# A sparse graph layer on one core: each packed word carries its own number, and the overflow tests move to the end

**Profile.** How to read it: one execution, slowest core, us unless ns; L and a number is a source line. 1 busy time by engine, 2 the same in 40 slices (tenths; PEclk the granted TensorE clock), 3 DMA queues, 4 the chain that set the end, 5 groups by cost and what they waited for, 6 DMA issues and landing times.

```text
span 403.7 us, 8147 instructions
## 1 busy us (share of the span) xinstructions
PE 220.3 (55%) x2580; PEld 187.6 (46%) x2586; DVE 244.2 (61%) x1233; ACT 118.5 (29%) x349; POOL 168.7 (42%) x180
## 2 busy tenths in 40 slices
PE   7922123255591843906705718878058695868740
PEld 3922112255491843906705608555036573647530
DVE  2010734869889899897598897774814453555330
ACT  3610121040413513505214424413511332332302
POOL 0000004728138074281570481730077777777700
PEclk9975555555585685775855857978668889896965
DMA  6999999999999999999710110300012333323210
GB/s 180 396 426 412 395 413 414 395 420 412 424 414 411 417 413 377 384 417 397 257 35 0 48 41 28 81 9 26 27 45 54 77 81 80 72 55 80 78 34 30
DMA packets 22298, 88.34 MB, mean 219 GB/s; under 512 B 4082, under 2 KB 8691, under 8 KB 14068
## 3 DMA queue, kind: packets, MB, share of 16 engines
q1 hardware_dynamic: 11700, 71.73, 44.1%
q0 software_dynamic: 4608, 9.74, 9.5%
q10 hardware_dynamic: 5952, 6.42, 4.5%
HBM read 81.46 MB, written 6.42 MB: 218 GB/s over the span
## 4 chain that ended last, share of the span: by engine, by line
DMA 28%; DVE 21%; issue 14%; POOL 14%; PE 11%; ACT 4%; SPq 4%; DVEq 1%; POOLq 0%; ACTq 0%
DMA s_ring<-adj_cols 23%; POOL s_gathered L350 13%; DMA s_gathered<-scaled_rows,s_idx 5%; DVE s_where L752 3%; SPq L323 2%; PE s_ps_att L493 2%; DVE s_top L748 2%; PE s_ps_att L551 2%; DVE s_spread L839 1%; ACT s_words_sb L588 1%; PE s_ps_words L424 1%; PE s_ps_shift L481 1%; DVE s_stats L995 1%; PE s_ps_slot L435 1%; DVE s_att L977 1%
## 5 line engine op out<-in xcount | busy, mean ns | idle before, releaser
L350 POOL DMA_INDIRECT s_gathered<-table_rows,s_idx x72 | 71.8, 997 | 165.6 <-PE s_ps_att L493 73.5
L350 POOL DMA_INDIRECT s_gathered<-scaled_rows,s_idx x72 | 69.3, 963 | 48.9 <-DMA scaled_rows<-s_scaled 27.2
L391 PE MATMUL s_ps_words<-s_pack_w,s_ring 128*128 128x8 bf16 x1024 | 33.5, 173 | 52.3 <-DMA s_ring<-adj_cols 52.0
L391 PEld LDWEIGHTS s_ps_words<-s_pack_w,s_ring 128*128 128x128 bf16 x1024 | 30.6, 103 | 54.7 <-DMA s_ring<-adj_cols 54.1
L551 PE MATMUL s_ps_att<-s_select,s_gathered 128*128 128x256 f32 (+1 forms) x144 | 32.5, 376 | 19.1 <-DMA s_gathered<-scaled_rows,s_idx 19.0
L551 PEld LDWEIGHTS s_ps_att<-s_select,s_gathered 128*128 128x128 f32 x144 | 25.9, 206 | 27.8 <-DMA s_gathered<-scaled_rows,s_idx 24.8
L493 PE MATMUL s_ps_att<-s_gathered,s_select 128*128 128x132 f32 x240 | 38.3, 332 | 1.0 <-DVE s_gathered L947 1.0
L493 PEld LDWEIGHTS s_ps_att<-s_gathered,s_select 128*128 128x128 f32 x240 | 36.8, 242 | 2.0 <-DVE s_gathered L947 2.0
L435 PE MATMUL s_ps_slot<-s_by_slot,s_select 128*128 128x64 f32 x240 | 32.1, 299 | 2.6 <-POOL s_select L311 2.6
L748 DVE MAX8 s_top<-s_words_sb 128x8 f32<-128x128 f32 x64 | 13.2, 278 | 33.2 <-ACT s_words_sb L588 27.4
L435 PEld LDWEIGHTS s_ps_slot<-s_by_slot,s_select 128*128 128x128 f32 x240 | 31.6, 216 | 2.8 <-issue 2.8
(11 more groups left out here) (153 smaller groups left out, 500.5 us busy)
## 6 DMA issues: line engine op xcount, KB each, us to landing
s_ring<-adj_cols SPq DMA_DIRECT2D x64, 1024.0 KB, 8.3
table_rows<-s_table ACTq DMA_DIRECT2D x4, 544.0 KB, 11.4
s_hidden<-x_cols SPq DMA_DIRECT2D x4, 512.0 KB, 6.0
scaled_rows<-s_scaled ACTq DMA_DIRECT2D x8, 256.0 KB, 2.3
out<-s_result ACTq DMA_DIRECT2D x8, 256.0 KB, 2.5
s_gathered<-table_rows,s_idx POOLq DMA_INDIRECT x72, 5.7
s_gathered<-scaled_rows,s_idx POOLq DMA_INDIRECT x72, 2.7
s_cst<-consts SPq DMA_DIRECT2D x1, 212.5 KB, 2.5
```

The source lines that it names most:

```text
L350: pool.indirect_dma_start(out=gathered[:, half, c, 0:width], out_offset=None, in_=source, in_offset=bass.IndirectOffsetOnAxis(ap=idx[:, ha ...
L391: ins = nc.tensor.matmul(ps_words[:, j, block:WORDS:BLOCKS], lhsT=values[:, b, j * P:(j + 1) * P, 1], rhs=pack_w[:], start=True, stop=True)
```

**Old kernel.**

- median of 3 runs: 408.07 us (405.31 to 410.42)
- profiled execution, own time: 405.46 us
- its span: 403.7 us
- VectorE busy: 244.2 us, 61%
- TensorE busy: 220.3 us, 55%
- GpSimd busy: 168.7 us, 42%
- ScalarE busy: 118.5 us, 29%
- `s_ring<-adj_cols`, 64 loads: 1024 KB each, 8.3 us from issue to landing
- `DVE MAX8 s_top<-s_words_sb` x64: 13.2 us, 278 ns each
- VectorE idle before it: 33.2 us, of which 27.4 released by `ACT s_words_sb`
- HBM read: 81.46 MB

**Reference program.**

```python
def reference(x, adj, L0_gnn_W, L0_gnn_a_l, L0_gnn_a_r, L1_gnn_W, L1_gnn_b):
    # layer 0: attention over the neighbours, 4 heads
    mask = (adj + eye) > 0
    Wh = (x @ W.T).reshape(n, HEADS, D_K)
    e = score_l[:, :, None] + score_r.T[None, :, :]
    e = where(e >= 0, e, 0.2 * e)
    alpha = softmax(where(mask[:, None, :], e, -inf), axis=2)
    x = layernorm(x + elu(einsum('nhm,mhd->nhd', alpha, Wh).reshape(n, 128)))
    # layer 1: normalised sum over the neighbours
    A2 = adj + 2.0 * eye
    dis = rsqrt(sum(A2, axis=1))
    out = relu((A2 * dis[:, None] * dis[None, :]) @ x @ W1.T + b)
    return layernorm(x + out)
```

**Modification.** The weights that pack the bits are multiplied by 256, and one matmul per two tiles first writes the word's number (0 to 255) into PSUM, on which the packing then adds; so the low eight bits of a word are its place. `find` drops `max_index`, reads the place by a bitwise and of the converted word, and builds each key from the power of two and the place. Keys of empty words fall below a bound and are cut once, after the sort. The tests for overflow are collected for all panels (`all_top`, `left_over`) and done once after the turns. ScalarE copies the words in two instructions of two tiles, and then makes four `Sign` passes with an accumulated sum, which count the words that aren't empty; these sums replace the sums of the copies. The transposed `x` and `hidden` now share the buffer of `x_sb`, so its load waits until the projection is done; `result` shares the buffer of the words. The constants grow by 256 columns.

```diff
@@ -33,6 +33,9 @@
 WORDS = N // BITS
 BWORDS = P // BITS
 LEVELS = 3
+CODE = 256
+EXPONENT = 127 + 8
+FIRST_KEY = EXPONENT * WORDS
...
@@ -63,7 +66,8 @@
 C_LOW = C_BASE + PANELS
 C_HIGH = C_LOW + BLOCKS
 
-C_ROWS = C_HIGH + BLOCKS
+C_CODE = C_HIGH + BLOCKS
+C_ROWS = C_CODE + WORDS
...
         x_sb = sb("x_sb", [P, BLOCKS, D])
+        hidden = x_sb
+        x_t = x_sb[:].rearrange("p b d -> p (b d)")
...
-        packed_sum = sb("packed_sum", [P, BLOCKS])
-        last_key = sb("last_key", [P, BLOCKS])
+        signs = sb("signs", [P, BLOCKS])
+        sign_of = sb("sign_of", [P, TILES, WORDS], BF16)
...
-        hidden = sb("hidden", [P, BLOCKS, D])
-        x_t = hidden[:].rearrange("p b d -> p (b d)")
-        top = sb("top", [P, LEVELS + 1, TILES, SLOTS])
-        where = sb("where", [P, TILES, SLOTS], U32)
-        word_key = sb("word_key", [P, TILES, SLOTS])
-        bit = sb("bit", [P, 2, TILES, SLOTS], I32)
-        key_tmp = sb("key_tmp", [P, LEVELS + 1, TILES, SLOTS])
+        top = sb("top", [P, TILES, SLOTS])
+        all_top = sb("all_top", [P, BLOCKS, SLOTS])
+        rest = sb("rest", [P, LEVELS - 1, TILES, SLOTS])
+        left_over = sb("left_over", [P, BLOCKS, SLOTS])
+        power = sb("power", [P, LEVELS, TILES, SLOTS], I32)
+        whole = sb("whole", [P, TILES, SLOTS], I32)
+        code = sb("code", [P, TILES, SLOTS], I32)
+        is_key = sb("is_key", [P, TILES, SLOTS])
         all_keys = sb("all_keys", [P, TILES, LEVELS, SLOTS])
         rest_keys = sb("rest_keys", [P, TILES, LEVELS * SLOTS])
-        keys = sb("keys", [P, TILES, SLOTS])
+        raw_keys = sb("raw_keys", [P, TILES, SLOTS])
+        keys = sb("keys", [P, BLOCKS, SLOTS])
...
-        result = sb("result", [P, 2, TILES, D])
-        bad = sb("bad", [P, 4, BLOCKS])
+        result = words_sb[:].rearrange("p j w -> p (j w)").rearrange("p (k j d) -> p k j d", k=2, j=TILES)
+        bad = sb("bad", [P, 5, BLOCKS])
...
@@ -336,6 +348,7 @@
                 sp.dma_start(x_t[:, cols], x_cols[:, cols]).then_inc(x_t_loaded[k], 16)
             for k in range(LOADS):
                 load(0, k)
+            sp.wait_ge(proj_done, BLOCKS)
             sp.dma_start(x_sb[:], x_rows.rearrange("(b p) d -> p b d", p=P)).then_inc(x_loaded, 16)
@@ -383,14 +396,17 @@
                 pe.wait_ge(adj_loaded[k], 16 * q + 16)
                 if k == 0:
 
-                    wait(pe, words_summed, TILES * q)
+                    wait(pe, words_summed, 2 * TILES * q)
+                    for h in range(TILES // 2):
+                        nc.tensor.matmul(ps_words[:, 2 * h:2 * h + 2, :].rearrange("p j w -> p (j w)"), lhsT=one_w[:],
+                                         rhs=code_w[:], start=True, stop=True, skip_group_check=True)
                 values = ring[:, k, :].bitcast(BF16).rearrange("p (b n two) -> p b n two", b=LBLOCKS, two=2)
                 for b in range(LBLOCKS):
                     block = k * LBLOCKS + b
                     for j in range(TILES):
                         ins = nc.tensor.matmul(ps_words[:, j, block:WORDS:BLOCKS],
                                                lhsT=values[:, b, j * P:(j + 1) * P, 1], rhs=pack_w[:],
-                                               start=True, stop=True)
+                                               start=False, stop=True, skip_group_check=True)
                 ins.then_inc(words_packed, 1)
...
@@ -578,15 +595,18 @@
             def words(q):
 
                 act.wait_ge(words_packed, LOADS * q + LOADS)
                 wait(act, words_taken, q)
+                for h in range(TILES // 2):
+                    nc.scalar.activation(words_sb[:, 2 * h:2 * h + 2, :], ps_words[:, 2 * h:2 * h + 2, :], ACT.Copy)\
+                        .then_inc(words_copied, 1)
                 for j in range(TILES):
-                    nc.scalar.activation(words_sb[:, j, :], ps_words[:, j, :], ACT.Copy,
-                                         accum_out=packed_sum[:, one(TILES * q + j)]).then_inc(words_summed, 1)
+                    nc.scalar.activation(sign_of[:, j, :], ps_words[:, j, :], ACT.Sign, bias=eps[:, 2:3],
+                                         accum_out=signs[:, one(TILES * q + j)]).then_inc(words_summed, 2)
 
             def distances(q, js):
...
             nc.vector.memset(eps[:, 1:2], 2.0).then_inc(set_up, 1)
+            nc.vector.memset(eps[:, 2:3], 0.5 - CODE).then_inc(set_up, 1)
...
             nc.vector.tensor_copy(pack_w[:], cst[:, C_PACK:C_PLACE]).then_inc(set_up, 1)
             nc.vector.tensor_copy(before_w[:], cst[:, C_BEFORE:C_PACK]).then_inc(set_up, 1)
+            for h in range(2):
+                nc.vector.tensor_copy(code_w[:, h * WORDS:(h + 1) * WORDS], cst[0:1, C_CODE:C_CODE + WORDS])\
+                    .then_inc(codes_ready, 1)
...
-            FIND, PLACE, INDEX, SLOT = 7 * TILES + 5 * LEVELS + 10, 4, 7, 3
+            FIND, PLACE, INDEX, SLOT = 5 * TILES + 3 * LEVELS + 8, 3, 7, 3
...
             def find(q, half):
@@ -743,75 +768,74 @@
                 mark, settle, link, taken = counter(dve, vec_find, FIND, q)
                 sides = [(j, s, words_sb[:, j, s * WORDS // 2:(s + 1) * WORDS // 2]) for j in range(TILES)
                          for s in range(2)]
-                dve.wait_ge(words_summed, TILES * q + TILES)
+                dve.wait_ge(words_copied, TILES // 2 * (q + 1))
                 gated()
-                mark(*(nc.vector.max(top[:, 0, j, 8 * s:8 * s + 8], w) for j, s, w in sides))
-                yield
-                settle()
-                gated()
-                mark(*(nc.vector.max_index(where[:, j, 8 * s:8 * s + 8], top[:, 0, j, 8 * s:8 * s + 8], w)
+                mark(*(nc.vector.max(top[:, j, 8 * s:8 * s + 8], w)
                        for j, s, w in sides))
-                exponent, power = bit[:, 0, :, :], bit[:, 1, :, :]
+                yield
+                settle()
+                dve.sem_inc(words_taken, 1)
+
+
+                v = top[:]
+                mark(nc.vector.tensor_copy(all_top[:, tiles(q), :], v),
+                     nc.vector.tensor_copy(whole[:], v),
+                     nc.vector.tensor_scalar(power[:, 0, :, :], v.bitcast(I32), 0xFF << 23, None, ALU.bitwise_and))
+                yield
+                settle()
+                mark(nc.vector.tensor_scalar(code[:], whole[:], CODE - 1, None, ALU.bitwise_and))
                 for level in range(LEVELS):
 
-                    v = top[:, level, :, :]
-                    mark(nc.vector.tensor_scalar(exponent, v.bitcast(I32), 23, None, ALU.logical_shift_right),
-                         nc.vector.tensor_scalar(power, v.bitcast(I32), 0xFF << 23, None, ALU.bitwise_and))
+                    after = rest[:, level, :, :] if level < LEVELS - 1 else left_over[:, tiles(q), :]
+                    mark(nc.vector.tensor_tensor(after, v, power[:, level, :, :].bitcast(F32), ALU.subtract))
                     if level == 0:
                         yield
                         settle()
-                        dve.sem_inc(words_taken, 1)
-
-                        mark(*(nc.vector.tensor_scalar(word_key[:, :, 8 * s:8 * s + 8], where[:, :, 8 * s:8 * s + 8],
-                                                       float(s * WORDS // 2 + 1 - 127 * WORDS), None, ALU.add)
-                               for s in range(2)))
-                    else:
-                        mark(nc.vector.scalar_tensor_tensor(out=all_keys[:, :, level - 1, :],
-                                                            in0=top[:, level - 1, :, :], scalar=0.0,
-                                                            in1=key_tmp[:, level - 1, :, :], op0=ALU.is_gt,
-                                                            op1=ALU.mult))
-                    yield
-                    settle()
-                    mark(nc.vector.scalar_tensor_tensor(out=key_tmp[:, level, :, :], in0=exponent, scalar=float(WORDS),
-                                                        in1=word_key[:], op0=ALU.mult, op1=ALU.add),
-                         nc.vector.tensor_tensor(top[:, level + 1, :, :], v, power.bitcast(F32), ALU.subtract))
-                    yield
-                    settle()
-                mark(nc.vector.scalar_tensor_tensor(out=all_keys[:, :, LEVELS - 1, :], in0=v, scalar=0.0,
-                                                    in1=key_tmp[:, LEVELS - 1, :, :], op0=ALU.is_gt, op1=ALU.mult),
-                     nc.vector.tensor_tensor(key_tmp[:, LEVELS, :, :], top[:, 0, :, :], top[:, LEVELS, :, :],
-                                             ALU.subtract))
-                yield
-                settle()
-
-                mark(nc.vector.tensor_reduce(found[:, tiles(q)], key_tmp[:, LEVELS, :, :], AX_X, ALU.add))
+                    mark(nc.vector.scalar_tensor_tensor(out=all_keys[:, :, level, :], in0=power[:, level, :, :],
+                                                        scalar=2.0 ** -23 * WORDS, in1=code[:], op0=ALU.mult,
```

(132 more changed lines are left out.)

**Forecast.** The prediction took VectorE, fallen behind the loads while the DMA engines were also nearly full, as the bound. From 408 us it took 12 us for four turns and added 1.5 us: about 397 us, range 391 to 404.5.

**Effect.** New time over old: 0.9699, so faster.

The changed kernel took 395.48 us (median of 4 runs, 394.0 to 395.55) beside 406.88 us for the kernel before: a ratio of 0.9699, with a 95% interval of 0.9627 to 0.9772. Its profiled execution took 395.47 us, with a span of 393.7 us (403.7 before). VectorE is busy for 223.0 us (244.2 before), ScalarE for 128.7 us (118.5 before). A second measurement, beside runs of its own of the kernel before (406.11 us), gave 393.84 us, ratio 0.9672 (0.9618 to 0.9727); its ratio is that of the fast runs, and its profiled execution was a slow one (398.48 us), so all traces are compared with that of the first.

A forecast was written before the change was run, and what follows sets the result against it.

The forecast's parts named there:

- VectorE has fallen behind the loads: Second half of the `adj` read: DMA share 1.00, VectorE busy 27.23 of 30 us; last loads, long landed, packed only at 220.11 us.
- taken off the end, once for each turn in which VectorE is behind: What `find` loses shortens the whole run once per turn with VectorE behind, about four turns counting the last search.
- About 3 us a turn, four turns, 12 us: In `find`'s turns: place searches plus eight or nine small VectorE instructions removed, about 3 us a turn, 4 x 3 = 12 us.
- 2.2 us for the place searches: In `find` on VectorE: the searches for the places cost about 2.2 us a turn, which the change removes.
- The strongest way to no gain, shorter turns refilled by waits, 404 us: Rival: waits for full DMA engines refill VectorE's turns, only the last search shortens, about 404 us; within 2% had 0.27.
- The allowance of 1 us for what stands against the gain: Four `Sign` passes on ScalarE, mostly behind `find`'s start, and two short matmuls: 1 us allowed in all.
- The overflow tests grow by 3.5 us and cost 0 to 1 us: Tests at the end gain two passes and two reductions, about 3.5 us, nearly fitting into 3.6 us before the gather.
- 397 us: Forecast time of the whole changed kernel: 408 - 12 + 1.5, about 397 us; faster by over 2% with 0.7.

**Why the prediction was right.**

The main cause: in the turns of panels 4 to 7, the last four that search, VectorE is the engine that is behind, and the change shortens its search, so each of these turns ends earlier. Half to two thirds of the gain is the removed search for the places (`max_index`). With it put back in all turns, and the loop's idle time at its second pass as in the changed kernel, the kernel took 399.58 us, between the 393.84 us of the changed kernel and the 406.11 us of the kernel before: 5.7 us of the 12.3 us. With it put back in the turns of panels 4 to 7 alone, it took 0.989 of the time of the kernel before, where the changed kernel takes 0.967 to 0.970: about two thirds. Each of these ratios is good to 0.4 to 0.8%, so the share is a rough one. The remainder comes with the rest of the change (fewer small steps, a start that doesn't wait for the sums of ScalarE's copies); which of its parts brings how much was not separated.

- **"VectorE has fallen behind the loads" and "taken off the end, once for each turn in which VectorE is behind":** right. The searches of panels 1 to 3 start 0.2 to 1.2 us earlier than before; those of panels 5, 6 and 7 by 3.75, 5.8 and 9.0 us. The place searches put back in the turns of panels 0 to 3 alone moved the start of layer 1's first gather by 0.4 us, against a kernel with the same idle time at the loop's second pass and no search added (286.23 and 285.86 us); put back in all turns, they cost 7.25 us more than in those early turns alone (405.78 and 398.53 us, both with that same idle time).
- **About 3 us a turn, four turns, 12 us:** near in sum, and in part by luck. The search shrank by 3.9 us in panel 4, by 3.3 us in panel 5 and by 2.2 us in panel 7. The starts of searches came 2.7, 2.0 and 3.25 us closer together in the turns that begin with panels 4, 5 and 6: 7.9 us where the sum has 9. The last turn, counted with a full 3 us, brought 0.9 us up to the first gather of layer 1: the end of its search comes 11.2 us earlier than before, the last of its spreads (`s_spread`) 10.4 us and its first step on gathered rows (`by_slot`) 9.9 us. Another 1.1 us was there before the search of panel 4, which the sum didn't have. That gather starts 9.9 us earlier.
- **2.2 us for the place searches:** right as time on the engine. What they cost at the end is less sure. Put back in the late turns they delayed the first gather of layer 1 by 5.35 us in the trace, and raised the time by 1.9 to 2.2%, 8 to 9 us; four turns of 2.1 us are 8.4 us. In the trace VectorE's other waits became shorter: for the gathered rows 3.3 instead of 5.9 us, for TensorE's `ps_att` 5.0 instead of 7.6 us.
- **The strongest way to no gain, shorter turns refilled by waits, 404 us:** it happened in part, and not only at the DMA engines. VectorE's first step on gathered rows (`by_slot`) waits 5.9 us in all for the gathers, where it waited 2.2 us before, and its waits for TensorE's sums (`ps_att`) grew from 3.5 to 7.6 us.
- **The allowance of 1 us for what stands against the gain:** this was the weak term. It named ScalarE's `Sign` passes and the matmuls. The search no longer waits for ScalarE in the late turns (0.38 to 0.54 us before). What was given back is elsewhere: in the waits just named, and in VectorE's spreads, the four comparisons, one for each tile, that hand out a panel's edges (`s_spread`). Since the search is shorter, they now fall beside GpSimd's selects (four `tensor_scalar` that build 0/1 matrices for the matmuls) in the turns of panels 4, 5 and 7 and take 0.56 instead of 0.35 us, four a turn, 0.85 us. With the selects held back until the spreads are done, the kernel ran at 0.9625 of the time of the kernel before, the changed kernel at 0.967 to 0.970. If this difference holds (the intervals overlap), 2 to 3 us were lost here, where the allowance had 1 us for everything; the range covered that.
- **The overflow tests grow by 3.5 us and cost 0 to 1 us:** they cost nothing. From the last step of layer 0 (`s_off_mean_dis`) to the index copy it is 3.54 us (278.11 to 281.65 us), where it was 1.28 us (287.99 to 289.27 us). That is 2.3 us more, and the gather waits for the stored rows until 282.98 us anyway.
- **397 us:** it set out from 408 us, a median of three runs; with a fourth run the kernel before took 406.88 us. The forecast fall was 11 us, and the medians give 11.4 us, the spans of the two profiled executions 10.0 us.

**What to carry to other kernels.**

An average share of the span (VectorE 61%) doesn't tell what a shorter step is worth: find the turns in which its engine is the one behind, and count the saving once for each. When a step gets shorter, look at what now runs beside its neighbours; here 0.85 us of the 3.9 us that the search of panel 4 lost went to an overlap that the longer step had prevented. And when an experiment changes the number of instructions ahead of a loop, compare the idle time at the loop's next pass before reading the result.

**What the runs showed of the hardware.**

**The number of instructions ahead of a loop changed the stall at its second pass by 5 us.** VectorE's loop has two passes of two panels each. At the start of the second it stands still for 5.5 to 5.8 us in the kernel before, the changed kernel and three variants of it, and for 10.6 to 10.8 us in three others that differ in the number of VectorE instructions ahead of the loop. 68 semaphore increments that nobody waits for moved it from 5.8 to 10.6 us, and the time from 393.84 to 398.18 us; 60 increments ahead of the loop, in the kernel with the place searches in all turns, moved it from 10.8 to 5.5 us. The Trainium skill, Runtime: NRT & Kernel Launch, section "Instruction fetch mechanics", says that a taken branch whose target isn't in the current window of two pages makes the engine fetch that page before it goes on. The trace agrees that there is such a stall; the page's reason for it was not seen itself.

**This 16-bit `tensor_scalar` of VectorE is slowed by GpSimd's `tensor_scalar`.** A spread of 128x512 (f16 to bf16) takes 0.35 us alone and 0.56 us beside GpSimd's selects. Four selects take 3.70 us beside the spreads and 3.32 us where they ran before; but held back behind the spreads they take 3.69 us too, so their own slowing isn't shown to come from the spreads. The spreads beside them start every 0.93 to 0.96 us, about the length of one select (3.70 / 4 = 0.93 us). The `tensor_tensor` steps of 128x384 between the spreads keep their 0.55 us. The Trainium skill, SBUF — State Buffer, section "SBUF: two separate sides", says of the port pair that the two engines share that it is "an **exclusive lock**, not a bandwidth split". The even spacing of the spreads fits that, and holding the selects back removed every slow spread. The `tensor_tensor` steps, which run beside the selects at their full speed, don't show such a lock.
